# 128 rows of zeros and of the bias, one for each partition, in place of a single shared row in a GNN stack

**Trace summary.** One profiled execution on the slowest core, in us unless ns is written; L12 is line 12 of the kernel. 1 busy time (PEld: TensorE's weight loads), 2 busy tenths in 40 slices (PEclk: granted clock), 3 DMA queues, 4 the chain that ended last, 5 costly groups with the idle time before them and its releaser, 6 DMA issues. The chain is left out here.

```text
span 5974.4 us, 90835 instructions
## 1 busy us (share of the span) xinstructions
PE 3795.8 (64%) x17737; PEld 2742.0 (46%) x17737; DVE 4121.5 (69%) x12090; ACT 3394.3 (57%) x8743; POOL 4164.1 (70%) x4331
## 2 busy tenths in 40 slices
PE   5664599910028883000888799989988995666665
PEld 1110377710016662000555577767767774444443
DVE  9777688867752225776888766656656775767676
ACT  9783366633235553322888755556656774565655
POOL 0777677657777775776776477767767776777775
PEclk9655699955559996555999999999999997787887
DMA  0666699956679995666888688989989994545454
GB/s 6 205 209 210 198 295 298 292 190 202 207 224 285 286 290 199 202 209 223 304 313 317 257 312 318 318 289 321 316 267 306 321 323 153 162 154 163 152 166 132
DMA packets 387422, 1432.53 MB, mean 240 GB/s; under 512 B 100122, under 2 KB 156744, under 8 KB 281016
## 3 DMA queue, kind: packets, MB, share of 16 engines
q1 hardware_dynamic: 185832, 934.62, 42.9%
q0 software_dynamic: 201424, 496.26, 31.5%
HBM read 881.97 MB, written 569.45 MB: 243 GB/s over the span
## 5 line engine op out<-in xcount | busy, mean ns | idle before, releaser
L137 POOL DMA_INDIRECT gcn_e_rows<-z,dst_other x784 | 760.6, 970 | 332.5 <-issue 220.2
L1308 PE MATMUL hop_e_out_ps<-w_hop,hop_e_hT 128*128 128x260 f32 x3136 | 832.9, 389 | 0.0
L1588 PE MATMUL gcn_n_out_ps<-w_gcn,gcn_n_hT 128*128 128x256 f32 x3136 | 813.9, 383 | 0.0
L1125 ACT ACTIVATE gcn_e_run<-gcn_e_run_ps 128x256 f32<-128x256 f32 x784 | 300.2, 383 | 719.7 <-DVE gcn_e_run_ps L1098 688.8
L1192 PE MATMUL gcn_e_carry<-gcn_e_run,dst_fix 128*128 128x256 f32 x4 | 2.4, 716 | 1027.7 <-ACT gcn_e_run L1125 1027.7
L1308 PEld LDWEIGHTS hop_e_out_ps<-w_hop,hop_e_hT 128*128 128x128 f32 x3136 | 539.5, 192 | 65.7 <-ACT hop_e_hT L1340 10.8
L137 POOL DMA_INDIRECT gin_e_rows<-in_x,src_other x392 | 380.0, 969 | 271.1 <-POOLq L113 152.0
L1098 DVE SCALAR_TENSOR_TENSOR gcn_e_run_ps<-gcn_e_run_ps,gcn_e_flag,gcn_e_rows 128x256 f32<-128x256 f32 x784 | 386.4, 493 | 254.4 <-DMA gcn_e_rows<-z,dst_other 214.0
L1588 PEld LDWEIGHTS gcn_n_out_ps<-w_gcn,gcn_n_hT 128*128 128x128 f32 x3136 | 540.0, 192 | 41.4
L2018 PE MATMUL gat_out_ps<-w_gat,gat_hT 128*128 128x260 f32 x1568 | 529.5, 471 | 2.3 <-ACT gat_XT L2046 2.1
L1637 ACT ACTIVATE gcn_n_hT<-gcn_n_hT_ps 128x256 f32<-128x256 f32 x784 | 300.2, 383 | 389.8 <-PE gcn_n_hT_ps L1575 389.5
(11 more groups left out here) (370 smaller groups left out, 11322.0 us busy)
## 6 DMA issues: line engine op xcount, KB each, us to landing
gcn_n_X<-z SPq DMA_DIRECT2D x98, 1024.0 KB
runs<-gcn_e_run SPq DMA_DIRECT2D x96, 1024.0 KB
x<-gcn_n_O SPq DMA_DIRECT2D x49, 1040.0 KB
hop<-hop_e_made SPq DMA_DIRECT2D x49, 1040.0 KB
hop_e_first_made<-hop SPq DMA_DIRECT2D x49, 1040.0 KB
hops<-hop_e_made SPq DMA_DIRECT2D x49, 1040.0 KB
hop_n_X<-x SPq DMA_DIRECT2D x49, 1040.0 KB
z<-gin_n_O SPq DMA_DIRECT2D x49, 1024.0 KB
```

The costliest lines, as they stand in the source:

```text
L137: return e.indirect_dma_start(out=out, out_offset=None, in_=table, in_offset=bass.IndirectOffsetOnAxis(ap=index, axis=0))
L1125: e.activation(run[b][:, t, :], run_ps[t % RUNS][:, 0:D], ACT.Copy).then_inc(copied, 1)
L1308: last = e.matmul(out_ps[o][:, 0:WIDE], hT[t % RINGS][:, k, :], weight[:, k, :], start=(k == 0), stop=(k == KC - 1))
L1588: last = e.matmul(dst, hT[o][:, k, :], weight[:, k, :], start=(k == 0 and bias is None), stop=(k == KC - 1))
```

**Old kernel.**

| what | value |
|---|---|
| measured, median of 3 | 5971.35 us (5969.11 to 5982.18) |
| profiled execution | 5976.05 us, span 5974.4 us |
| busy: POOL, DVE, PE, ACT | 70%, 69%, 64%, 57% of the span |
| DMA in 700 to 1180 us (GIN nodes) | share 1.00, 290 GB/s |
| DMA in 1760 to 2230 us (first GCN nodes) | share 0.99, 285 GB/s |
| DMA in 3460 to 3900 us (first hop) | share 0.90, 319 GB/s |
| DMA in 3960 to 4400 us (second hop) | share 0.98, 318 GB/s |
| DMA in 4470 to 4920 us (hop nodes) | share 1.01, 313 GB/s |
| DVE waiting for gathered rows: GIN, first GCN, hop nodes | 17.0, 362.2, 29.3 us |

**Reference program.**

```python
# layer 0, GIN
agg = segment_sum(x[dst], src, N);  out = ((agg + x) @ W1 + b1) @ W2 + b2
# layer 1, GCN with self loops, twice
h = x @ W;  out = segment_sum(h[src] * norm[:, None], dst, N)
# layer 2, two hops
for _ in range(2):
    fstack.append(segment_sum(edge_val[:, None] * fstack[-1][dst], src, N))
out = concatenate(fstack, -1) @ W + b
# layer 3, attention over heads, per edge: the first N edges make the N rows
```

**Change tried.** The row behind `runs` and behind `hops` becomes 128 rows, filled at the same places in the program as before. A node in partition p without edges gets the index NP + p in place of NP, from a per-partition operand in the computation of `end`.

```diff
--- before.py
+++ after.py
@@ -161,7 +161,8 @@
         self.identh = sb("identh", [P, P], F16)
         self.ones = sb("ones", [P, P], BF16)
         self.onesT = sb("onesT", [P, T], F32)
-        self.zero_row = sb("zero_row", [1, D], F32)
+        self.zero_rows = sb("zero_rows", [P, D], F32)
+        self.absent = sb("absent", [P, 1], F32)
         self.sign = sb("sign", [P, 14], F32)
 
     def sb(self, name, shape, dt):
@@ -217,7 +218,7 @@
 
             e.memset(edges["other"][:, 0:T], 0).then_inc(padded, 1)
             e.memset(edges["weight"][:, :], 0.0).then_inc(padded, 1)
-            e.memset(c.zero_row[:, :], 0.0).then_inc(zeroed, 1)
+            e.memset(c.zero_rows[:, :], 0.0).then_inc(zeroed, 1)
             e.memset(c.ones[:, :], 1.0)
             e.memset(c.onesT[:, :], 1.0)
             for table in tables:
@@ -227,6 +228,7 @@
             e.tensor_copy(c.node_f[:, :], num[:, :])
             e.tensor_copy(c.iota_free[:, :], num2[:, :])
             then(e.tensor_copy(c.iota_part[:, :], part[:, :]))
+            e.tensor_scalar(c.absent[:, :], c.iota_part[:, :], float(s.NP + 1), None, ALU.add)
             for q in range(7):
                 ins = e.tensor_scalar(floors[:, q:q + 1], c.iota_part[:, :], (2 ** q - 1) / 2, 2.0 ** -q,
                                       ALU.subtract, ALU.mult)
@@ -253,7 +255,7 @@
                             ).then_inc(loaded, 16)
                 if dst is edges["key"]:
                     e.wait_ge(zeroed, 1)
-                    e.dma_start(runs[s.NP:s.NP + 1, :], c.zero_row[0:1, :]).then_inc(zero_put, 16)
+                    e.dma_start(runs[s.NP:s.NP + P, :], c.zero_rows[:, :]).then_inc(zero_put, 16)
             e.wait_ge(loaded, 16 * 9)
             e.wait_ge(zero_put, 16)
 
@@ -519,7 +521,7 @@
         then(e.tensor_copy(row_sum[:, :], self.hist_ps[:, 0:1]))
         then(e.tensor_scalar(sums[:, :], sums[:, :], row_sum[:, 0:1], None, ALU.add),
              e.tensor_scalar(blank[:, :], count[:, :], 0.0, None, ALU.is_equal))
-        then(e.tensor_scalar(count[:, :], sums[:, :], -1.0, float(s.NP + 1), ALU.mult, ALU.add))
+        then(e.tensor_scalar(count[:, :], sums[:, :], -1.0, self.c.absent[:, 0:1], ALU.mult, ALU.add))
         then(e.tensor_tensor(out=count[:, :], in0=count[:, :], in1=blank[:, :], op=ALU.mult))
         then(e.tensor_tensor(out=count[:, :], in0=count[:, :], in1=sums[:, :], op=ALU.add))
         then(e.tensor_scalar(self.tabs["end"][:, 0:T], count[:, :], -1.0, None, ALU.add))
@@ -795,7 +797,7 @@
         then(e.tensor_tensor(out=offset[:, :], in0=count[0][:, :], in1=count[1][:, :], op=ALU.subtract))
 
         then(e.tensor_scalar(tmp[:, :], count[1][:, :], 0.0, None, ALU.is_equal))
-        then(e.tensor_scalar(prod[:, :], count[0][:, :], -1.0, float(s.NP + 1), ALU.mult, ALU.add))
+        then(e.tensor_scalar(prod[:, :], count[0][:, :], -1.0, self.c.absent[:, 0:1], ALU.mult, ALU.add))
         then(e.tensor_tensor(out=prod[:, :], in0=prod[:, :], in1=tmp[:, :], op=ALU.mult))
         then(e.tensor_tensor(out=prod[:, :], in0=prod[:, :], in1=count[0][:, :], op=ALU.add))
         then(e.tensor_scalar(prod[:, :], prod[:, :], -1.0, None, ALU.add))
@@ -1281,7 +1283,7 @@
                         store(lg, lb)
 
                 if not first_hop:
-                    e.dma_start(out[s.NP:s.NP + 1, :], bias[0:1, :]).then_inc(bias_put, 16)
+                    e.dma_start(out[s.NP:s.NP + P, :], bias[:, :]).then_inc(bias_put, 16)
                 run_groups(e, s, body)
                 if not first_hop:
                     e.wait_ge(bias_put, 16)
@@ -2164,10 +2166,10 @@
 
     with ExitStack() as ctx:
         c = Core(nc, s, ctx)
-        runs = dram("runs", (s.NP + 1, D))
+        runs = dram("runs", (s.NP + P, D))
         sorted_src, sorted_dst = dram("sorted_src", (4 * s.NP,)), dram("sorted_dst", (s.NP, 4))
         z1, z2, x3 = (dram(n, (s.NP, D)) for n in ("z1", "z2", "x3"))
-        x2, hop1, hops = dram("x2", (s.NP, WIDE)), dram("hop1", (s.NP, WIDE)), dram("hops", (s.NP + 1, WIDE))
+        x2, hop1, hops = dram("x2", (s.NP, WIDE)), dram("hop1", (s.NP, WIDE)), dram("hops", (s.NP + P, WIDE))
         scores = dram("scores", (s.NP, H))
         spill = dram("spill", (T, D))
 
```

**Predicted.** The prediction took full DMA engines to hold the GCN and GIN node stages above GpSimd's pace (490.0 us of adds), which sets the pace once rows are spread: 5971 - 41 - 26 + 1 = 5905 us, range 5882 to 5942.

**Outcome.** Faster: a run takes 0.97% less time than it did.

The changed kernel takes 5919.08 us, the median of 6 runs (5914.18 to 5923.00), where the kernel before took 5976.07 us on the same chip (6 runs, 5969.11 to 5982.18). The ratio is 0.9903, with a 95% interval from 0.9893 to 0.9913: 57 us are gone.

A forecast was written before the change was run, and what follows sets the result against it.

The forecast's parts named there:

- the cause: Gathers of nodes without edges: the one zero row is slow to read many times at once, not the traffic around it.
- the main term: First GCN node stage: adds return from 531.2 us to GpSimd's pace of 490.0, all 41 us counted.
- The step that failed: GIN node stage: engines come below full, GpSimd sets the pace again; about 26 of 35 us, uneven x loads may hold some.
- Not much to give: Last node stage and second hop: the last node stage keeps up despite the one row, so neither has much to win.
- larger writes: Writes of zeros and bias for the larger tables: about 1 us more.
- The strongest way to slower: Two full node stages: repeated row was cheap, 128 rows grow queue share 6.3%, about 65 us, 6036 us; slower 0.03.

**Why the prediction came out as it did.**

The prediction was 5905 us (5882 to 5942), 66 us less than the 5971 it started from; measured were 5919.08 us, 57.0 less than the kernel before beside it. The direction, the cause and the main term held; one term was half as large. That the sum came so near is in part luck: on another chip, where the kernel before took 5954.43 us, spreading the rows by tile in both index tables brought only 24.1 us, and the prediction had nothing for such a difference.

**The cause.** The prediction said that one row read by all nodes without edges is slow to read, and that the traffic around it is not. That is the main cause of the gain. With the larger tables but every such node still reading the first row, the kernel took 5955.32 us beside 5954.43 us before the change on that chip, ratio 1.0002, and the software queue kept 45.5% of the DMA engines in the first GCN node stage. With two rows in place of one, the queue took 30.9% there, and the kernel 5924.47 us beside 5972.19 us before, nearly all that 128 rows bring (5919.74 us). One part of that statement did not hold: the row is not slow because it is read many times at once. With the row chosen by the tile, so that all nodes without edges of one gather still read the same row and the next gather another, the queue took 32.2% there and the kernel 5930.30 us beside 5954.43. What costs is that gather after gather reads the same row; why it does, no run shows.

**The main term.** The first GCN node stage was to come back to GpSimd's pace of 490.0 us of adds, worth 41 us. Its adds went from 531.2 to 494.3 us, 36.9 less, and the stretch from its first gather up to the first add of the second GCN node stage, edges included, from 1077.0 to 1033.7 us: 43.3 us. With the rows spread by target only, that stretch fell to 1035.6 us and the kernel by 21.1 us, on a chip where the stretch with one row was 1058.1 us.

How a slow queue holds up a stage shows in the price of a MB. The other queue, the hardware queue with the loads and stores, in the first GCN node stage (1760 to 2230 us) before and after:

```profile
q1 hardware_dynamic: 11945, 86.97, 50.1%
...
q1 hardware_dynamic: 13168, 95.95, 55.6%
```

Share times window over MB, the software queue cost 0.485 x 470 / 46.78 = 4.87 us a MB with one row and 0.306 x 470 / 48.21 = 2.98 with 128; the hardware queue beside it cost 0.501 x 470 / 86.97 = 2.71 and 0.556 x 470 / 95.95 = 2.72. The hardware queue's own packets were not slower; it had to leave more of the engines' time to the other queue while those were full, 0.99 before and 0.86 after. The Trainium skill, "DMA: Bandwidth & Descriptors", section "Queues, rings and completion order", says that an engine takes turns between its queues, a whole packet at a time; by that rule dear packets of one queue take time from the other without making its packets dearer, and the trace agrees, 2.71 and 2.72.

**The step that failed.** "The engines come below full, and GpSimd sets the pace again" was said of the GIN node stage too, for about 26 us of the 35 that its adds stood above 490.0. The term was mis-sized: the stage won 12.8 us (554.3 to 541.5), and its DMA engines stayed full, 1.00 before and after, with the software queue at 41.0% and 39.7%. The trace before shows two reasons: GpSimd's gathers there, and what VectorE waited for beside rows.

```profile
L137 POOL DMA_INDIRECT gin_n_A<-runs,src_end x392: 940/946/1238, 676.8 to 1179.4; - x196
...
DVE gin_n_h L1684 <- DMA gin_n_X<-in_x: 36.5, 38, 2.6
...
q1 hardware_dynamic: 13001, 89.77, 58.4%
```

First, 490.0 us was not GpSimd's pace in this stage. Its gathers began over 502.6 us, where the hop nodes' began over 488.9, because some took longer (976 ns in the mean beside 946); with the change they still began over 501.8 us, with no gap above 0.3 us between them. So about 13 of the 35 us were GpSimd's own. Why its gathers take longer there was not tried.

Second, the loads of x, which are cut unevenly, held the stage up as well, where the prediction gave them 9 us. VectorE waited 36.5 us for them and 17.0 for gathered rows, and the hardware queue cost 0.584 x 480 / 89.77 = 3.12 us a MB, beside 2.71 in the GCN stage. In this stage, where GpSimd hardly waited, what there is to win is how far the last add lies behind the last gather: 34.9 us before and 22.9 with the change. With the three loads (112 partitions, 15 and 1) made one of 128, which loads other rows of x in the later groups, it was 8.9 us (on another chip), VectorE no longer waited for x, the DMA share fell to 0.84, the software queue to 30.1%, the hardware queue to 0.542 x 480 / 94.12 = 2.76 us a MB and the stage to 531.1 us, though TensorE was as busy as before (461 of 480 us). The same gathers were dear for a second reason that the change does not touch: 41.0% in the GIN stage looked like the second hop's 43.0%, which was all row.

The Trainium skill, same page, section "Why a DMA increments its semaphore by 16 and not by 1", says that a load runs on the largest number of engines up to 16 that divides both of its sides' slowest dimensions. By it, as an estimate, 112 partitions go to 16 engines and 15 to 15, so most bytes are spread nearly evenly; which engines ran is not seen in any run here, and why the cut loads make the gathers beside them dearer stays open.

**Terms left out.** "Not much to give" was right of the stages that already ran at GpSimd's pace, but not quite zero: 5.4 us in the hop nodes and 1.3 in the second hop, where the queue fell from 43.0% to 30.5% and almost nothing came of it; another 2.2 came from the second GCN node stage. Against them, the part up to the GIN node stage took 5.2 us more, where 1 was counted for larger writes. Only 0.3 of that came before the first gather of the GIN edge stage; nearly all the rest lies in that stage. All seven profiles of kernels with the larger tables show it 1.5 to 5.7 us longer than the one profile of the kernel before (498.1 us from first gather to last), whichever row was read. Its cause was not tried.

**The strongest way to slower,** that the repeated row is the cheap one, was perhaps half of a truth. With 128 rows the second hop takes 30.5% for 46.11 MB, the first hop with its scattered rows 36.1% for 46.75 MB, so repeats look cheap once they are spread, where a single row cost 43.0%. The two hops also read different tables, and no run parts that from the repeats.

**What to carry to other kernels.**

When many indices of a gather point at one filler row, look at the share of the DMA engines that the gather's queue takes beside a stage with like gathers and no filler: here 43.0% in the second hop beside 36.7% in the first, and 30.5% once the filler was spread. A second copy of the row already takes most of the cost away. Full DMA engines do not yet mean that it pays: the second hop, at a DMA share of 0.98 but already at the pace of its gathers' issue, gave 1.3 us for a fall of 12.5 points in the queue's share. Read GpSimd's pace from the stage itself, from its first gather to its last: where GpSimd does not wait in between, only what the last add lags behind is to be won. Before all of that is put down to the filler, ask which transfers the consumer waits for: here loads in three uneven pieces cost another 10 us or so and kept the engines at 1.00.

**What was not expected of the hardware.**

- Two neighbouring rows of 1 KB in place of one are nearly enough to free the first GCN node stage: 30.9% of the engines, beside 45.5 to 48.5% with one and 30.7% with 128.
- Reading the same row for all nodes of one gather costs little as long as the next gather reads another: 32.2% beside 30.7%.
- The price of the one row is not constant: from the first gather of the first GCN node stage to the first add of the second, 1077.0 us passed in the profile before and 1058.1 us on another chip (with the larger tables, one row read), while with spread rows (128 or two) it was 1033.7 to 1036.8 us in all six profiles.
- A load cut into 112, 15 and 1 partitions made the gathers running beside it dearer, 39.7% in place of 30.1% of the engines at almost the same bytes (49.57 and 48.17 MB), and its own queue too, 0.600 x 480 / 91.66 = 3.14 us a MB in place of 2.76.
